# Work for the next batch moved around the change of unit on TensorE, and half of one transposition moved into the attention

**Profile.** How to read it: one execution, slowest core, us unless ns; L and a number is a source line. 1 busy time by engine, 2 the same in 40 slices (tenths; PEclk the granted TensorE clock), 3 DMA queues, 4 the chain that set the end, 5 groups by cost and what they waited for, 6 DMA issues and landing times.

```text
span 2482.5 us, 118006 instructions
## 1 busy us (share of the span) xinstructions
PE 2325.3 (94%) x54599; PEld 1080.0 (44%) x54599; DVE 1516.6 (61%) x3340; ACT 2177.7 (88%) x2424; POOL 382.2 (15%) x375
## 2 busy tenths in 40 slices
PE   6899999998999999999999999999999999999997
PEld 4333343345634343334663334333465333333355
DVE  6355555568755555556774555555677555556567
ACT  5899999995499999999559999999856999999953
POOL 1200110003510010000441002000054000200143
PEclk9999999999999999999999999999999999999998
DMA  8100110006110021000611003000161000300001
GB/s 227 56 21 21 46 42 16 8 8 131 52 46 21 21 55 21 12 8 7 131 52 46 20 21 64 12 12 8 41 114 53 12 12 16 60 12 12 8 14 61
DMA packets 49876, 99.22 MB, mean 40 GB/s; under 512 B 7888, under 2 KB 32464, under 8 KB 48992
## 3 DMA queue, kind: packets, MB, share of 16 engines
q1 hardware_dynamic: 42880, 76.92, 11.4%
q0 software_dynamic: 6496, 14.69, 3.4%
HBM read 57.45 MB, written 34.08 MB: 37 GB/s over the span
## 4 chain that ended last, share of the span: by engine, by line
ACT 64%; PE 19%; issue 8%; DVE 4%; DMA 2%; POOL 1%; SPq 0%; DVEq 0%; ACTq 0%; POOLq 0%
ACT p_sb L818 42%; ACT area L818 21%; PE slot L1813 5%; PE slot L1793 5%; PE slot L1679 4%; PE slot L1661 2%; POOL p_sb L673 1%; DVE p_sb L1137 1%; DMA m_dram<-negmax_t 1%; ACT area L833 1%; ACT p_sb L834 1%; DMA part_dram<-p_sb 1%; PE slot L1773 1%; PE slot L1697 0%; DVE rden L953 0%
## 5 line engine op out<-in xcount | busy, mean ns | idle before, releaser
L818 ACT ACTIVATE p_sb<-slot 128x1024 f32<-128x1024 f32 x1360 | 1305.2, 1076 | 17.0 <-PE slot L1661 16.5
L1661 PE MATMUL slot<-q_st,k_st 50*32 50x512 f16 x16384 | 831.6, 381 | 89.8 <-ACT p_sb L818 48.1
L818 ACT ACTIVATE area<-slot 128x1024 f32<-128x1024 f32 x688 | 685.2, 1074 | 36.8 <-PE slot L1661 36.4
L1679 PE MATMUL slot<-p_sb,v_sb 64*32 64x512 f32 x10880 | 713.9, 590 | 0.0
L1661 PEld LDWEIGHTS slot<-q_st,k_st 50*32 50x32 f16 x16384 | 232.0, 89 | 891.7 <-ACT p_sb L818 571.8
L1679 PE MATMUL slot<-area,v_sb 64*32 64x512 f32 x5504 | 362.2, 591 | 2.3 <-ACT area L818 2.3
L1011 DVE SCALAR_TENSOR_TENSOR second<-slot,second 128x256 f32<-128x256 f32 x64 | 27.0, 421 | 407.5 <-PE slot L1472 407.5
L987 DVE TENSOR_REDUCE hid_one<-slot 128x256 f32<-128x512 f32 x256 | 164.8, 685 | 131.1 <-PE slot L1446 126.0
L1679 PEld LDWEIGHTS slot<-p_sb,v_sb 64*32 64x32 f32 x10880 | 189.7, 106 | 47.5 <-issue 6.3
L1813 PE MATMUL slot<-wf_parts,p_sb 128*128 128x256 f16 x1536 | 178.6, 274 | 11.0 <-POOL p_sb L673 11.0
L936 DVE TENSOR_REDUCE o_sb<-slot 128x512 f32<-128x1024 f32 x64 | 78.4, 1225 | 175.5 <-PE slot L1679 175.5
(11 more groups left out here) (148 smaller groups left out, 2341.0 us busy)
## 6 DMA issues: line engine op xcount, KB each, us to landing
part_dram<-p_sb SPq DMA_DIRECT2D x16, 1024.0 KB, 4.1
xn<-x SPq DMA_DIRECT2D x16, 512.0 KB, 4.2
second<-x SPq DMA_DIRECT2D x32, 256.0 KB, 3.2
ffn_dram<-second SPq DMA_DIRECT2D x32, 256.0 KB, 2.1
area<-ffn_dram SPq DMA_DIRECT2D x16, 512.0 KB, 5.0
out<-area SPq DMA_DIRECT2D x15, 512.0 KB, 3.2
k_st<-part_dram SPq DMA_DIRECT2D x24, 256.0 KB, 12.6
k_st<-part_dram POOLq DMA_DIRECT2D x48, 128.0 KB, 3.7
```

The lines of the kernel that those rows point to most:

```text
L818: act.activation(ring[n % RING], slot[n % 2][:, :], ACT.Exp, scale=0.25 / GROW ** 2).then_inc(exp_done, 1)
L1661: mm = pe.matmul(slot[n % 2][ROW * j:ROW * (j + 1), r * CHUNK:(r + 1) * CHUNK], k_st[rows_, pair, at:at + ROW], q_st[rows_, pair, c_ * CHU ...
L1679: mm = pe.matmul(o_banks[ROW * j:ROW * (j + 1), r * CHUNK:(r + 1) * CHUNK], v_flat[rows_of(r), a, kt, at:at + ROW], ring[n % RING][rows_of ...
```

**Timings so far.**

- time, median of 3 runs: 2489.43 us (2487.16 to 2490.48)
- the profiled execution, own time: 2484.1 us
- its span: 2482.5 us
- TensorE busy (matmul): 2325.3 us, 94%
- ScalarE busy: 2177.7 us, 88%
- VectorE busy: 1516.6 us, 61%
- exponentials L818: 2048, of 1074 to 1076 ns each
- idle time of ScalarE ahead of an exponential, by scores L1661: 36.4 us + 16.5 us
- mean granted TensorE clock: 0.992 of full speed
- chain that ended last: ScalarE 64%, TensorE 19%, issue 8%, VectorE 4%

**Computes.**

```python
def mha(xin, wq, bq, wk, bk, wv, bv, wo, bo):          # 8 heads of 16
    q, k, v = ...                                       # xin @ w.T + b, split by head
    scores = jnp.einsum('bshd,bthd->bhst', q, k) * (1.0 / np.sqrt(DK))
    a = jax.nn.softmax(scores, axis=-1)
    o = jnp.einsum('bhst,bthd->bshd', a, v).reshape(b, s, DH)
    return o @ wo.T + bo

xn = _layernorm(x)                                      # x is (4, 2048, 256)
xh = xn[:, :, :DH]
x1 = layernorm(xh + mha(xh, ...1), g1, be1)
xs = holt(xn, 0.1, 0.1)                                 # level and trend, a scan over the sequence
xsh = xs[:, :, :DH]
x2 = layernorm(xsh + mha(xsh, ...2), g2, be2)
y = jnp.concatenate([x1, x2], axis=-1)
y_ff = relu(y @ w_ff1.T + b_ff1) @ w_ff2.T + b_ff2
out = x + layernorm(y + y_ff, g_ff, be_ff) + (relu(xn @ W1 + b1) @ W2 + b2)
```

**Modification.** The four products of a local state leave step 14 and are issued in the next unit, between its two first score tiles and its first values (`between_units`); the carry product (`ahead_ends`) leaves step 15 and follows behind those first values. This holds for units 3, 5, 7 and 9. In units 11 and 13 the smoothing products and the carry product, now cut into four quarters of 128 columns, are spread: a quarter each at steps 14 and 15, two smoothing products and one carry quarter between the units, the last carry quarter behind the first values. New at steps 14 and 15 of units 5 and 7 are the transposes of the first two chunks of the second half of `xn`, for the next batch, two tiles a step; VectorE rounds and splits them (`turned_ahead`). In the prologue the use that made those (`turned_rest`, `i` = 0: eight transposes, one ScalarE rounding and one VectorE split) is left out, in three of the four prologues. VectorE takes the copies ahead of, or in units 3, 9, 11 and 13 behind, `second_sums` of the next unit instead of at the end of the unit.

```diff
@@ -76,8 +76,9 @@
 OUT_KT, OUT_KTS = 1, 3 * HB // 4
 RING, AHEAD, EARLY = 6, 3, 2
 NORM_UNITS, Y_UNITS = [3, 5, 7, 9], {11: 0, 13: 1, 15: 2}
-STATE_UNITS, SMOOTH_UNITS, AHEAD_KT = [3, 5, 7, 9], [11, 13], 14
-AHEAD_SAVED = {3: 2, 5: 4, 7: 6, 9: 7, 11: 8, 13: 9}
+STATE_UNITS, SMOOTH_UNITS, TURN_UNITS, AHEAD_KT = [3, 5, 7, 9], [11, 13], [5, 7], 14
+AHEAD_SAVED = {3: 2, 5: 5, 7: 8, 9: 9, 11: 10, 13: 11}
+AHEAD_MADE = {3: 1, 5: 3, 7: 5, 9: 6, 11: 7, 13: 8}
 SUM_ROW, FIRST_COLUMN = [DK, DK - 1], [0, -DK]
 NEWTON = 3
 RSQRT_STEPS = 3 + 3 * NEWTON
@@ -731,11 +732,11 @@
                             copy(order.turn[i], xt[0][:, i * SLOT:(i + 1) * SLOT]).then_inc(act_saved, 1)
 
                     def turned_rest():
-                        for i in range(2):
+                        for i in range(2) if before is None else (1,):
                             use = order.turn[2 + i]
                             act.wait_ge(work_made, w0 + use + 1)
                             act.activation(xt_hi[:, 1, i * SLOT:(i + 1) * SLOT], slot[use % 4][:, :], ACT.Identity, scale=X_GROW)\
-                                .then_inc(act_saved, 1)
+                                .then_inc(act_saved, 1 if before is None else 2)
 
                     def round_smoothed(i):
                         if before is None:
@@ -1114,12 +1115,12 @@
                             .then_inc(xt_split, 1)
 
                     def split_turned_rest():
-                        for i in range(2):
+                        for i in range(2) if before is None else (1,):
                             use = order.turn[2 + i]
                             tok = slice(i * SLOT, (i + 1) * SLOT)
                             dve.wait_ge(act_saved, SAVES * b + order.turn_saved[2 + i] + 1)
                             dve.scalar_tensor_tensor(xt_lo[:, 1, tok], slot[use % 4][:, :], X_GROW, xt_hi[:, 1, tok], ALU.mult, ALU.subtract)\
-                                .then_inc(work_read, 1)
+                                .then_inc(work_read, 1 if before is None else 2)
 
                     def split_smoothed(halves=(0, 1)):
                         for i in halves:
@@ -1247,13 +1248,21 @@
 
                 def states_ahead(b, k):
                     loc = HOLT_ROWS - 2 * (CT - 1)
-                    dve.wait_ge(ahead_made, 6 * b + k + 1)
+                    dve.wait_ge(ahead_made, AHEAD_MADE[SMOOTH_UNITS[-1]] * b + AHEAD_MADE[STATE_UNITS[k]])
                     dve.tensor_copy(state[loc:HOLT_ROWS, k, :], side[loc:HOLT_ROWS, 0:P]).then_inc(ahead_saved, 1)
                     if k + 1 < CHUNKS:
                         dve.tensor_copy(state[0:2, k + 1, :], side[0:2, 0:P]).then_inc(ahead_saved, 1)
 
+                def turned_ahead(b, k):
+                    tok = slice(k * CHUNK, (k + 1) * CHUNK)
+                    dve.wait_ge(ahead_made, AHEAD_MADE[SMOOTH_UNITS[-1]] * b + AHEAD_MADE[TURN_UNITS[k]] - 1)
+                    step(dve.tensor_scalar(xt_hi[:, 1, tok], side[:, CHUNK:2 * CHUNK], X_GROW, None, ALU.mult))
+                    step.settle()
+                    dve.scalar_tensor_tensor(xt_lo[:, 1, tok], side[:, CHUNK:2 * CHUNK], X_GROW, xt_hi[:, 1, tok], ALU.mult, ALU.subtract)\
+                        .then_inc(ahead_saved, 1)
+
                 def smoothed_ahead(b, k):
-                    dve.wait_ge(ahead_made, 6 * b + CHUNKS + k + 1)
+                    dve.wait_ge(ahead_made, AHEAD_MADE[SMOOTH_UNITS[-1]] * b + AHEAD_MADE[SMOOTH_UNITS[k]])
                     dve.wait_ge(stored, 16 * (CHUNKS * b + 1))
                     dve.tensor_copy(xt[1][:, k * CHUNK:(k + 1) * CHUNK], side[:, 0:CHUNK]).then_inc(ahead_saved, 1)
 
@@ -1265,8 +1274,16 @@
                         if n % 2:
                             hidden_pair(b, i, HB // 2 - 1)
                         if n % 2 == 0:
+                            if next_norm and n - 1 in TURN_UNITS:
+                                turned_ahead(b, TURN_UNITS.index(n - 1))
+                                states_ahead(b, STATE_UNITS.index(n - 1))
                             if n > 0:
                                 second_sums()
+                            if next_norm and n - 1 in STATE_UNITS and n - 1 not in TURN_UNITS:
+                                states_ahead(b, STATE_UNITS.index(n - 1))
+                            if next_norm and n - 1 in SMOOTH_UNITS:
+                                smoothed_ahead(b, SMOOTH_UNITS.index(n - 1))
+                            if n > 0:
                                 invert(0)
                             hidden_pair(b, i, 0)
                             if n > 0:
@@ -1297,10 +1314,6 @@
                                 first_y(b, Y_UNITS[n])
                             for t in range(HT):
                                 second_tile(b, i, t)
-                            if next_norm and n in STATE_UNITS:
-                                states_ahead(b, STATE_UNITS.index(n))
-                            if next_norm and n in SMOOTH_UNITS:
-                                smoothed_ahead(b, SMOOTH_UNITS.index(n))
 
                 def nets(b):
                     first_y(b, CHUNKS - 1)
@@ -1493,16 +1506,16 @@
 
                         pe.wait_ge(work_read, w0 + j + 1)
 
-                    def transpose8(j, src):
+                    def transpose8(j, uses, src):
                         free(j)
                         for t in range(8):
                             mm = pe.transpose(slot[j % 4][:, t * P:(t + 1) * P], src(t), ident)
-                        mm.then_inc(work_made, 1)
+                        mm.then_inc(work_made, uses)
 
                     def turned(parts):
                         for j in parts:
                             pe.wait_ge(normed, CHUNKS * b + 2 * (j % 2) + 2)
-                            transpose8(order.turn[j], lambda t: xn[:, 8 * (j % 2) + t, (j // 2) * DH:(j // 2 + 1) * DH])
+                            transpose8(order.turn[j], 2 if before is not None and j == 3 else 1, lambda t: xn[:, 8 * (j % 2) + t, (j // 2) * DH:(j // 2 + 1) * DH])
 
                     states = slot[0 if b else order.state % 4]
 
@@ -1620,7 +1633,7 @@
                         values(0)
                     maxima(0)
                     if before is not None:
-                        turned((2, 3))
+                        turned((3,))
                     else:
                         smoothing(lambda: turn(b, 0))
                         carried(3)
@@ -1635,7 +1648,7 @@
                         pe.wait_ge(xt_split, 2 * (b + 1))
                         transpose_y(before, 0, slot[order.y % 4]).then_inc(work_made, 1)
                     for i in range(2):
-                        transpose8(order.back + i, lambda t: xt[1][:, (8 * i + t) * P:(8 * i + t + 1) * P])
+                        transpose8(order.back + i, 1, lambda t: xt[1][:, (8 * i + t) * P:(8 * i + t + 1) * P])
                     maxima(1)
 
                 def scores(b, n):
@@ -1683,12 +1696,13 @@
 
                     def early_piece(unit, kt):
 
-                        if unit in AHEAD_SAVED and b < B - 1 and kt == AHEAD_KT + 1:
-                            ahead_ends(unit)
                         if unit % 2 == 0:
                             for d, at in enumerate(HIDDEN_KTS if unit else FIRST_HIDDEN_KTS):
                                 if kt == at + 1:
                                     hidden_part(b, unit // 2, d, 0, [(1, 0)], False)
+
+                    def side_read(unit):
+                        pe.wait_ge(net2_read, HT * (HALVES * b + unit // 2 + 1))
 
                     def local_state_ahead(k):
                         pe.wait_ge(normed, CHUNKS * (b + 1) + k + 1)
@@ -1701,33 +1715,54 @@
                         pe.matmul(side[0:2, 0:P], carry_state, state[0:2, k, :], start=False, stop=True, skip_group_check=True)\
                             .then_inc(ahead_made, 1)
 
-                    def smooth_ahead(k):
-                        for t in range(CT):
-                            pe.matmul(side[:, t * P:(t + 1) * P], xn[:, CT * k + t, 0:DH], holt[:, 0:P],
-                                      start=(t == 0), stop=False, skip_group_check=True)
-
-                    def carried_ahead(k):
-                        pe.matmul(side[:, 0:CHUNK], state[:, k, :], holt_carry, start=False, stop=True, skip_group_check=True)\
-                            .then_inc(ahead_made, 1)
-
-                    def ahead_products(unit):
-                        pe.wait_ge(net2_read, HT * (HALVES * b + unit // 2 + 1))
+                    def smooth_ahead(k, t):
+                        pe.matmul(side[:, t * P:(t + 1) * P], xn[:, CT * k + t, 0:DH], holt[:, 0:P],
+                                  start=(t == 0), stop=False, skip_group_check=True)
+
+                    def carried_ahead(k, t):
+                        return pe.matmul(side[:, t * P:(t + 1) * P], state[:, k, :], holt_carry[:, t * P:(t + 1) * P],
```

(36 more changed lines are left out.)

**Effect.** New time over old: 1.006, so slower.

The kernel after takes 2503.54 us (median of 5 runs, 2499.05 to 2505.53), the kernel before in the same rounds 2488.44 us. The ratio is 1.006 with a 95% interval of 1.0048 to 1.0071: 15 us slower, 12 to 18 us by the interval. The direction was forecast, the size was not: 2495.5 us and a range up to 2502 us.

A forecast was written before the change was run, and what follows sets the result against it. ScalarE's exponentials set attention's pace, TensorE having little to spare. States (+), smoothing (-) and prologue (-) summed to about 1.8 us a batch, 5.3 us for three, about 6 us with lost win-back: 2495.5 us, range 2487 to 2502.

The forecast's parts named there:

- a state unit costs 1.6 us instead of 0.9 us: Attention, state units' change: products ahead of the first values cost full length, 0.7 us more, four times a batch.
- a smoothing unit costs 1.45 us, 0.3 us less than before: Attention, smoothing units: 0.15 us gap overrun, 0.9 us between units, 0.4 us behind; 0.3 us less, twice a batch.
- the prologue wins 0.45 us: Prologue: one VectorE split of 1.18 us goes, the following split waits for ScalarE's rounding; about 0.45 us won.
- The transposes at steps 14 and 15: Attention, steps 14 and 15: the new transposes, about 0.4 us a step, fit their gaps.
- The way to the faster side: Products hide in the first values' wait, costing half; prologue gives full 1.2 us; about 2480 us; faster given 0.17.
- The sum of the prediction: Attention and prologue together: 4 x 0.7 - 2 x 0.3 - 0.45, about 1.8 us a batch, 5.3 us for three.

**Why the direction was right and the size too small.**

The kernel after is 15 us slower (12 to 18 us); about 6 us had been forecast. The main cause of the slowdown is where the state products were put, between a unit's first scores and its first values, and it was the cause that the prediction named. Moved alone, they cost 6.7 us by the ratio (3.0 to 10.5 us; 8.9 us by the medians), and 8.0 us by the trace: each of the twelve pairs of units with a state takes 60.63 us instead of 59.96 us.

- Step "a state unit costs 1.6 us instead of 0.9 us": right. Over a plain pair of 59.05 us it costs 1.58 us instead of 0.91 us. At steps 14 and 15 about 0.5 us a step is free and takes a part of the products. Between the new unit's first scores and its first values nothing is free: the second score tile waits 0.51 us for an exponential, the sums have been read by the time it is issued, and from the first values on TensorE runs without a pause while ScalarE has no tile in store. The state products delay the first values by 1.1 us, and the carry product the next scores by 0.46 us (1.33 us instead of 0.87 us behind the first values), together the 1.58 us. ScalarE shows one wait of 1.36 us, where in the kernel before it had two of 0.20 and 0.49 us; the difference is the 0.67 us by which the pair grew.
- Step "a smoothing unit costs 1.45 us, 0.3 us less than before": wrong. It costs 2.05 us, 0.3 us more than before, and moving it into pieces alone gave the same 2.05 us. The terms that were mis-sized are the pieces. A quarter at steps 14 and 15 was taken to overrun its gap by 0.15 us in all; a piece of two products in two shapes takes 0.94 us there, about 0.5 us is free, and the unit grows by 0.42 us (29.81 against 29.39 us). Between the units and behind the first values 1.3 us was counted, and it is 1.63 us. In one piece the four smoothing products and the carry product took 2.15 us of TensorE from start to the start of what follows, in pieces they take 3.13 us: two passes alone take 0.42 us, and 0.27 us as a part of eight in a row. That the change of shape on both sides is what costs is likely, not shown: groups in one shape follow each other without such a cost. Worth 3.6 us over six units.
- Step "the prologue wins 0.45 us": wrong in sign, for a cause that the sum did not hold, the clock. The work that was taken from VectorE was the binding one, and with the transposes kept on TensorE the stretch from VectorE's last reading of the sums to its first pass over the transposed row maxima does take 0.51 us less (30.60 against 31.11 us). But the left-out transposes had also kept TensorE busy. Without them it idled 1.64 us, and behind that its granted clock fell to the lower of its two levels, 1.2 GHz, for a part of the next microseconds (0.66 on the mean of five). In all three prologues the stretch then took 31.9 to 32.15 us instead of 31.1. The wait itself cost nothing, the products at the lower clock cost the 1.5 us. By the Trainium skill ("TensorE: Matmul & The Clock Gate", section "HAM oscillation — how this bites in real kernels") waits of about 3 to 5 us for data between short bursts of products brought the clock down again in another kernel. The trace agrees in the direction, and here a shorter wait was followed by the fall, 1.64 us, with the clock at 0.66. Filling the gap with useless transposes brought back about 6 us in the measured time, more than the 4.4 us that the three stretches show.
- The transposes at steps 14 and 15 cost nothing that shows, as predicted: the pairs with unit 5 take 60.63 us as those with 3 and 9. The pairs with unit 7 are 0.8 to 1.1 us longer in all three batches, by short stalls; in the kernel without these transposes they are 0 to 0.8 us longer too, so at most a part of that is theirs, and the runs do not settle it.
- The way to the faster side, that the products hide in the wait for the sums and the prologue gives more, did not come: neither half of it is in the trace.

The account: 8.0 us for the states, 1.8 us for the smoothing, 2.9 us for the prologues (against the kernel with the transposes made there, 31.11 us each), together 12.7 us of a measured 15 us (12 to 18 us). The sum of the prediction was 5.3 us; the two steps that failed, 3.6 us for the smoothing and 4.2 us for the prologues (a gain of 1.35 us forecast, a loss of 2.9 us measured), are more than the difference. With the clock kept up by the useless transposes the same account gives 8.3 us, and 9 us was measured (6 to 11 us).

A second profile of the kernel before (2490.1 us, the first took 2484.1 us) has as much in short stalls in attention as the profile after, about 8 us each. The profile after is 15.4 us longer than it: 9.8 us in the attention stages, which is the states and the smoothing, 4.9 us between the stages, of which 2.5 us lie in the stretches just named, and 0.7 us at the ends. What makes the other 2.4 us between the stages was not followed up. It is no more than what a mere shift of TensorE's instructions did: with 24 useless transposes at its start and no other change the kernel before took 6.5 us more, 2.6 us of it between the stages. The smoothing cut into pieces alone took 5.7 us more by the ratio, for 1.8 us in its units. How much of any one of these kernels' time is such a shift can't be told from these runs.

**What to carry to other kernels.**

A wait in the profile is not yet free room: put work there only if the engine idles behind it too, and if the consumer has a tile in store; right ahead of a restart in which the producer is saturated, every product is paid in full. Cut work into pieces by what a piece takes where it stands, among work of another shape (here 0.42 us from start to start for two passes instead of 0.27 us), not by its share of the whole. When work is taken out of a stage, ask what the engine does in the hole: if it is TensorE, keep it busy, or the clock may take back more than was won.

**What was not expected of the hardware.**

- An idle time of 1.64 us on TensorE, with 1.27 us of another and 1.07 us of work just ahead, was followed by the lower clock in all three prologues of the kernel after. The idle time of 1.27 us alone stands in the other kernels' prologues too, without a fall. In the last prologue of the kernels whose states stay at steps 14 and 15 there is one idle time of 1.58 or 1.59 us instead: in four profiles (the kernel before twice, shifted, and with the smoothing alone in pieces) the clock fell behind it once. The stretch took 31.76 us with the fall and 31.46 us without. So whether a fall comes behind a gap of this length is not settled by the gap alone.
- Shifting TensorE's program by 24 transposes slowed the kernel by 0.26% (0.15% to 0.36%), as much as some of the parts under study; why is open. A difference of that size between two kernels needs the trace, unit by unit, before it is given a cause.
- Two profiles of one and the same kernel had 2.2 and 7.9 us of short stalls of TensorE in attention, ended by nothing that the profile shows, up to 1.27 us long. They make most of the 6 us between these two executions (2484.1 and 2490.1 us).
